# Projecting the landmark values before the pseudo-inverse, and turning the residual by transposes

**Profile.** The page is one execution under the profiler, slowest core; times in us unless marked ns, Lnnn a source line. Parts: engine busy times, 40 slices in busy tenths (PEclk is TensorE's granted clock), DMA queues, the critical chain, the costliest instruction groups (busy, mean ns, idle before and its releaser), DMA issues.

```text
span 335.5 us, 5855 instructions
## 1 busy us (share of the span) xinstructions
PE 286.6 (85%) x1964; PEld 169.3 (50%) x1964; DVE 165.0 (49%) x423; ACT 145.1 (43%) x329; POOL 56.6 (17%) x63
## 2 busy tenths in 40 slices
PE   7999999999879998899988697787987779677884
PEld 3333333455338898799823556674424432234421
DVE  4462347327784488877663552216123942137620
ACT  2567857508165445456224202110151862426920
POOL 5069345410033000620000003220000000000001
PEclk9999989999997999999997769999997995899969
DMA  5920000000000000000000000000000000000000
GB/s 138 400 87 2 0 3 3 2 0 2 0 1 0 2 2 1 1 0 2 0 0 0 2 0 0 0 1 2 20 15 3 0 0 4 14 18 0 0 0 31
DMA packets 3941, 6.34 MB, mean 19 GB/s; under 512 B 1070, under 2 KB 3374, under 8 KB 3761
## 3 DMA queue, kind: packets, MB, share of 16 engines
q1 hardware_dynamic: 3778, 5.86, 5.3%
q10 hardware_dynamic: 144, 0.22, 0.3%
HBM read 5.82 MB, written 0.26 MB: 18 GB/s over the span
## 4 chain that ended last, share of the span: by engine, by line
PE 59%; DVE 17%; ACT 8%; issue 7%; DMA 5%; SPq 2%; DVEq 1%; ACTq 0%
PE ps L658 6%; PE ps L640 6%; PE ps L524 5%; DMA recB<-rec_b 4%; PE ps L895 4%; PE ps L901 3%; PE ps L1030 2%; PE ps L883 2%; ACT arena L1392 2%; PE ps L1142 2%; DVE rmax L1853 2%; PE ps L1022 1%; PE ps L835 1%; PE ps L756 1%; PE ps L1120 1%
## 5 line engine op out<-in xcount | busy, mean ns | idle before, releaser
L524 PE MATMUL ps<-xC,cstb 128*128 128x512 f32 x102 | 51.0, 644 | 0.0
L524 PEld LDWEIGHTS ps<-xC,cstb 128*128 128x128 f32 x102 | 20.4, 209 | 27.0 <-issue 26.7
L640 PE MATMUL ps<-arena,cstb 32*128 32x512 f32 x128 | 22.6, 633 | 0.9 <-ACT arena L1199 0.6
L502 POOL TENSOR_TENSOR ln_a<-tC,hC 128x512 f32<-128x512 f32 x1 | 1.3, 1266 | 106.3 <-DVE hC L1888 106.3
L493 POOL TENSOR_TENSOR arena<-w32b,cstb 128x1024 f32<-128x1024 f32 x4 | 7.6, 1896 | 64.6 <-PEq L1016 50.8
L1216 ACT ACTIVATE bds<-ps 128x512 f32<-128x512 f32 x29 | 15.6, 598 | 6.1 <-PE ps L640 6.1
L658 PE MATMUL ps<-bds,arena 128*32 128x256 f32 x160 | 17.4, 384 | 0.0
L895 PE MATMUL ps<-arena 128*128 128x160 f32 x96 | 15.3, 307 | 2.3 <-issue 1.2
L1392 ACT ACTIVATE arena<-ps,rmax 128x256 f32<-128x256 f32 x32 | 14.9, 471 | 5.2 <-DVE rmax L1853 5.2
L1149 PE MATMUL ps<-arena,w2c 128*32 128x512 f32 x32 | 13.5, 941 | 1.8 <-ACT arena L1409 1.8
L895 PEld LDWEIGHTS ps<-arena 128*128 128x128 f32 x96 | 13.3, 190 | 3.3 <-DVE arena L1716 1.9
(11 more groups left out here) (427 smaller groups left out, 609.6 us busy)
## 6 DMA issues: line engine op xcount, KB each, us to landing
toepb<-toep SPq DMA_DIRECT2D x1, 1536.0 KB
w32b<-w SPq DMA_DIRECT2D x1, 1225.0 KB
cstb<-cst SPq DMA_DIRECT2D x1, 836.0 KB
recA<-rec_a SPq DMA_DIRECT2D x4, 128.5 KB
w32b<-w SPq DMA_DIRECT2D x1, 288.0 KB, 3.0
w1b<-moe_w SPq DMA_DIRECT2D x1, 264.0 KB
xC<-x SPq DMA_DIRECT2D x1, 256.0 KB, 2.9
w2b<-moe_w SPq DMA_DIRECT2D x1, 256.0 KB
```

The lines of the kernel that those rows point to most:

```text
L524: mm(ps[bank], ident if lhs is None else lhs, xC if rhs is None else rhs, start=True, stop=True)
L640: last = mm(bank_of(item, j), spread[rows, half, :], hats[1 + 4 * kg + bi][rows, :], start=True, stop=True)
```

**Timings so far.**

| what | value |
|---|---|
| time, median of 3 | 334.84 us |
| span of the profiled execution | 335.5 us |
| TensorE matmul busy, whole span | 286.6 us (85%) |
| VectorE, ScalarE, GpSimd busy, whole span | 165.0, 145.1, 56.6 us |
| granted TensorE clock, 108 to 172 us | 1.00 in each stretch read |
| matmuls 128\*32 by 128x256, line 658 | 160 in 17.4 us |
| ScalarE, PSUM to SBUF, 128x512 and 128x256 | 0.60 and 0.38 us |
| VectorE, 128x512 and 128x256 | 0.69 and 0.42 us |

**Computes.**

```python
a1 = softmax(q @ kl.T)            # tokens x landmarks
a2 = softmax(ql @ kl.T)           # landmarks x landmarks
a3 = softmax(ql @ k.T)            # landmarks x tokens
z = pinv(a2)                      # 6 rounds of z = 0.25*z@(13I - xz@(15I - xz@(7I - xz)))
out = a1 @ (z @ (a3 @ v))
out = out + conv1d_over_tokens(v, res_w, 33 taps, one filter per head)
x = x + (out @ w_out + b_out)
```

**Change tried.** The reference's `out @ w_out` is regrouped. The landmark values a3 @ v are formed transposed, and eight matmuls multiply them by w_out ahead of the residual convolution (`w5`; the division by the sum of a3 moves to its copy). The residual convolution no longer comes out reversed, so `transpose` turns it instead of a matmul with a flip matrix, straight from `res`, without GpSimd's staging. The residual times w_out is put into two PSUM banks in round 5, and the attention is accumulated onto it there. VectorE multiplies a1 by its reciprocal sums, a quarter at the head of each of rounds 1 to 4, where GpSimd did so before; a1 is transposed a quarter at a time in rounds 2 to 5. After the rounds there remain z times `w5`, two small copies, the accumulation, two copies, the transposes and the add. The loop of rounds on TensorE and ScalarE is written out. The Toeplitz taps come from the host as a full array.

```diff
@@ TensorE
-                        last = mm(ps[2 + b // 4][:, (b % 4) * P:(b % 4) * P + P], a3T[:, c0:c0 + P],
-                                  V[:, c0:c0 + P], start=(t == 0), stop=(t == PT - 1))
+                        last = mm(ps[2 + b // 4][:, (b % 4) * P:(b % 4) * P + P], V[:, c0:c0 + P],
+                                  a3T[:, c0:c0 + P], start=(t == 0), stop=(t == PT - 1))
...
+            pe.wait_ge(S["w3_ev"], 1)
+            for b in range(B):
+                last = mm(ps[2][:, C * b:C * b + C], w3_bd[:, b, :, :], woutb, start=True, stop=True)
+            last.then_inc(S["w5_mm"], 1)
...
             for t in range(PT):
+                if t:
+                    pe.wait_ge(S["w5_ev"], 1)
                 for h in range(HEADS):
                     for s in range(PT):
-                        col = (1 - t + s) * P
+                        col = (1 + t - s) * P
...
+            def turn(src, count, bank, done):
+                for j in range(BG * PT):
+                    last = tr(ps[bank][:, j * P:j * P + P], src(j), ident)
+                last.then_inc(done, count)
+            attn = (ps[7], ps[5])
+            def meanwhile(it):
+                if 1 <= it <= BI:
+                    bi = it - 1
+                    if it > 2:
+                        pe.wait_ge(S["rT_ev"], it - 2)
+                    turn(lambda j: res[:, ((j % PT) * B + BG * bi + j // PT) * P:][:, 0:P], 1, 4 + it % 2,
+                         S["rT_mm"])
+                if it >= 2:
+                    bi = it - 2
                     pe.wait_ge(S["a1_norm"], bi + 1)
+                    if bi:
+                        pe.wait_ge(S["a1T_ev"], bi)
+                    turn(lambda j: a1[:, 512 * bi + j * P:512 * bi + j * P + P], 1, 6, S["a1T_mm"])
+                if it == PINV - 1:
+                    pe.wait_ge(S["rT_ev"], BI)
+                    for g in range(BG):
+                        for bi in range(BI):
+                            mm(attn[g][32 * bi:32 * bi + 32, 0:N], woutb,
+                               resT[:, 512 * bi + g * N:512 * bi + g * N + N], start=True, stop=False,
+                               skip_group_check=True)
...
             for b in range(B):
                 pe.wait_ge(S["y_bd"], 4 * PINV + 3 + b // 2)
-                last = mm(ps[b // 4][:, (b % 4) * P:(b % 4) * P + P], bdZ[:, b, :, :], w3_bd[:, b, :, :],
-                          start=True, stop=True)
-            last.then_inc(S["w2_mm"], 1)
...
+                if b == 1:
+                    pe.wait_ge(S["a1T_ev"], BI)
+                last = mm(ps[4 + 2 * (b % BG)][:, C * (b // BG):C * (b // BG) + C], bdZ[:, b, :, :],
+                          w5[:, C * b:C * b + C], start=True, stop=True)
+            last.then_inc(S["w4_mm"], 1)
+            for g in range(BG):
+                pe.wait_ge(S["w4_ev"], 2)
+                for bi in range(BI):
                     b = 2 * bi + g
+                    last = mm(attn[g][32 * bi:32 * bi + 32, 0:N], w4[:, C * (g * BI + bi):C * (g * BI + bi) + C],
+                              a1T[:, N * b:N * b + N], start=False, stop=True, skip_group_check=True)
+                last.then_inc(S["ao_mm"], 1)
             for g in range(BG):
+                pe.wait_ge(S["ao_evD"] if g else S["ao_ev"], 1)
@@ VectorE
+            def w5_out():
+                dve.wait_ge(S["w5_mm"], 1)
+                tt_(w5.rearrange("p (b c) -> p b c", b=B), ps[2][:, 0:B * C].rearrange("p (b c) -> p b c", b=B),
+                    small[:, 96:104].unsqueeze(2).to_broadcast([P, B, C]), ALU.mult).then_inc(S["w5_ev"], 1)
...
             with dve.Fori(1, PINV - 1) as it:
+                v = a1.rearrange("p (b r k) -> p b r k", b=BI, k=16)[:, bass.ds(it - 1, 1)]
+                dve.wait_ge(S["a1_sum"], BI)
+                tt_(v, v, sums[:, bass.ds(it - 1, 1)].unsqueeze(3).to_broadcast([P, 1, 32, 16]), ALU.mult
+                    ).then_inc(S["a1_norm"], 1)
                 pinv_step(it, bdY, 0)
...
+            dve.wait_ge(S["w4_mm"], 1)
+            v_.tensor_copy(w4[:, BI * C:B * C], ps[6][:, 0:BI * C]).then_inc(S["w4_ev"], 1)
+            dve.wait_ge(S["ao_mm"], 2)
+            v_.tensor_copy(lnC[:, N:2 * N], ps[5][:, 0:N]).then_inc(S["ao_evD"], 1)
+            dve.wait_ge(S["ao_evD"], 1)
             link(v_.memset(ps[5], 0.0))
-            dve.wait_ge(S["ao_mm"], 2)
+            dve.wait_ge(S["ao_mm"], 3)
@@ GpSimd
-            for bi in range(BI):
-                pool.wait_ge(S["a1_sum"], bi + 1)
-                v = arr3(a1[:, 512 * bi:512 * bi + 512], 16)
-                nc.gpsimd.tensor_tensor(v, v, small[:, 256 + 32 * bi:288 + 32 * bi].unsqueeze(2)
-                                        .to_broadcast([P, 32, 16]), ALU.mult).then_inc(S["a1_norm"], 1)
@@ ScalarE
+                if 1 <= it <= BI:
+                    turned(4 + it % 2, resT, it, S["rT_mm"], S["rT_ev"])
+                if it >= 2:
+                    turned(6, a1T, it - 1, S["a1T_mm"], S["a1T_ev"])
```

More of the change, by code:

```diff
@@ L59 @@
 for _n, _k in (("mask4", BI), ("eye32", C), ("negq", 1), ("par", len(PAR)), ("b_out", C), ("spread", PT * P), ("gather", PT * 32),
-               ("ident", P), ("flip", P), ("mask8", HEADS),
+               ("ident", P), ("mask8", HEADS),
                ("rep16", P), ("mask16", P), ("swap", P), ("dft", PT * 2 * N)):
@@ L65 @@
 CST_EARLY, CST_MID = CST["b_out"][1], CST["gather"][1]
-TOEP_PAD = 512
 REC_A = HID + 4 * C + 1
@@ L78 @@
     "sel_mm", "hat", "hat_sq", "g_mm", "ex_mm", "bank_act", "bank_dve",
-    "sq_pool", "gst", "dcn_mm", "x1_ready",
+    "sq_pool", "dcn_mm", "x1_ready",
     "conv_mm", "bn_ready", "feat", "fft_mm", "cgT_ev", "turned", "swap_mm", "norms", "l2",
@@ L84 @@
     "sim3_mm", "a3_max", "a3_exp", "a3T_mm", "a3T_ev", "w3_mm", "w3_ev", "sim1_mm", "a1_sub", "a1_exp",
-    "a1_norm", "a1_sum", "a1T_mm", "a1T_ev", "res_mm", "res_ev", "a2_sub", "a2_exp", "x_bd", "xT_mm", "xT_ev",
+    "a1_norm", "a1_sum", "w5_mm", "w5_ev", "rT_mm", "rT_ev", "a1T_mm", "a1T_ev", "res_mm", "res_ev", "a2_sub", "a2_exp", "x_bd", "xT_mm", "xT_ev",
     "y0_mm", "z0_set", "v_new", "y_bd", "yy_mm", "yy_ev", "lin_set", "rest_set", "wy_mm", "t_sum",
-    "cr_in", "cr_max", "w2_mm", "w2_ev", "w2_evD",
-    "oT_mm", "oT_ev", "ao_mm", "ao_ev",
+    "cr_in", "cr_max", "w4_mm", "w4_ev",
+    "ao_mm", "ao_ev", "ao_evD",
     "lg_mm", "lg_max", "lg_exp", "topk", "mT_mm", "mT_ev", "pl_mm", "pl_ev", "hid_mm", "hid_ev", "hidT_ev", "eo_mm",
@@ L229, in build @@
         cg = sb("cg", N)
-        qT, kT, V, a1, a1T, a3, a3T, res, oT = (ar(2048 * i, 2048) for i in range(9))
+        qT, kT, V, a1, a1T, a3, a3T, res, resT = (ar(2048 * i, 2048) for i in range(9))
         toepb = sb("toepb", HEADS * 384).rearrange("p (h n) -> p h n", h=HEADS)
@@ L237, in build @@
         bdZ = bdX
-        res_st = scr.rearrange("p (j n) -> p j n", j=BG * PT)
-        w2_bd = kT[:, 0:1024].rearrange("p (b h m) -> p b h m", b=B, h=HEADS)
+        w5, w4 = kT[:, 0:B * C], kT[:, B * C:2 * B * C]
         ql, kl, XM = (sb(n, P).rearrange("p (b m) -> p b m", b=B) for n in ("ql", "kl", "XM"))
@@ L359, in _ @@
             sp.dma_start(w32b[:, W32_EARLY:W32_COLS], w32[:, W32_EARLY:W32_COLS]).then_inc(S["late_in"], 16)
-            sp.dma_start(toepb, bass.AP(tensor=toep.tensor, offset=0, ap=[[1, P], [TOEP_PAD, HEADS], [1, 384]])
-                         ).then_inc(S["late_in"], 16)
+            sp.dma_start(toepb.rearrange("p h n -> p (h n)"), toep).then_inc(S["late_in"], 16)
             sp.dma_start(woutb, w_out).then_inc(S["late_in"], 16)
@@ L468, in _ @@
                                            ).then_inc(S["cr_max"], 1)
[L470 to L478, removed]
-            for bi in range(BI):
-                pool.wait_ge(S["a1_sum"], bi + 1)
-                v = arr3(a1[:, 512 * bi:512 * bi + 512], 16)
-                nc.gpsimd.tensor_tensor(v, v, small[:, 256 + 32 * bi:288 + 32 * bi].unsqueeze(2)
-                                        .to_broadcast([P, 32, 16]), ALU.mult).then_inc(S["a1_norm"], 1)
-            for bi in range(1, BI):
-                pool.wait_ge(S["res_mm"], BI + bi)
-                stage_residual(bi)
             with pool.Fori(0, LAYERS) as l:
@@ L875, in _ @@
             pe.wait_ge(S["late_in"], LATE)
+            pe.wait_ge(S["w3_ev"], 1)
+            for b in range(B):
+                last = mm(ps[2][:, C * b:C * b + C], w3_bd[:, b, :, :], woutb, start=True, stop=True)
+            last.then_inc(S["w5_mm"], 1)
             Vb = V.rearrange("p (b t n) -> p b t n", b=B, t=PT)
             pe.wait_ge(S["y_bd"], 2)
-            pe.wait_ge(S["w3_ev"], 1)
             for t in range(PT):
+                if t:
+                    pe.wait_ge(S["w5_ev"], 1)
                 for h in range(HEADS):
                     for s in range(PT):
-                        col = (1 - t + s) * P
+                        col = (1 + t - s) * P
                         last = mm(ps[2 * t + h // 4][:, (h % 4) * P:(h % 4) * P + P], toepb[:, h, col:col + P],
```

(74 more changed lines are left out.)

**Estimate beforehand.** TensorE was taken to set the pace through the rounds, a serial chain of matmuls and copies behind them. Losing 1.25 us ahead, gaining about 1.1 in the rounds and 4.2 behind was summed as -5.2: 329.6 us, between 327.6 and 331.8.

**Effect.** The changed kernel takes 349.91 us (median of four runs), against 334.54 us before. It is slower; the prediction was 329.6 us, faster, and the time lies far above its range.

The account below looks back on a forecast made before the run.

Parts of the forecast that it names:

- Early w_out products ahead of the rounds: Ahead of the rounds: 16 records push the residual convolution's end by about 1.7 us; half the 1.17 us wait absorbs some; 1.25 lost.
- The six rounds: Pseudo-inverse rounds: removing four VectorE delays gives back some 2.4 us; all told the rounds end about 1.1 us earlier.
- The projection of the residual: In round 5 on TensorE: 16 matmuls at 0.109 us each, about 1.75 us.
- the last round: Round 5: 0.44 us for a transpose and about 1.75 for the projection, instead of 1.75; a loss of 0.45 us.
- VectorE as the new pace of the rounds: Rounds 1 to 4: VectorE, loaded with a1, costs over 1.5 us each; slower by over 1% had 0.04 overall.
- The links behind the rounds: From the end of z times the landmark values to the add to T: about 3.5 us instead of 7.66, gaining 4.2.
- The sum is -5.2 us: Whole kernel: all gains and losses of the changed stage together shorten the time by 5.2 us, to 329.6 us.
- the removal of GpSimd's a1 products: In the rounds: GpSimd's four products held VectorE (line 1716: 1.03 us against 0.42); taking them away gains some 2.4 us.
- A later drop of the clock: Place not given: a later drop of the granted clock, together with VectorE-paced rounds, ends the time at 336 us.

**Why the prediction was wrong.**

The main cause of the slowdown: behind a maximum over all partitions, GpSimd's next tensor-tensor operation is held for about 7 us, and the change left the first product of the linear attention to be that operation, where TensorE waits for it. Before, GpSimd's four products that normalise a1 took the hold under the pseudo-inverse rounds. With one 128 by 4 product put behind the maximum, and nothing else altered, the changed kernel took 327.89 us instead of 349.91 and was 2% faster than the kernel before.

- **Early w_out products ahead of the rounds, forecast at a loss of 1.25 us: right in size, in part by luck.** The sixteen records took 1.71 us, TensorE's wait behind the residual convolution shrank from 1.17 to 0.73, and the first round began 1.35 us later, counted from the end of the a1 scores. The forecast put the wait down to work on a1 and took half of it as used up. The timelines show TensorE waiting for ScalarE's last copy of the residual out of PSUM: before, it came behind an exponential of a1 (128.61, 0.63 us) and started at 129.15; after, it started at 134.38, right behind the convolution, and the 0.73 that are left hold this copy of 0.60 us.
- **The six rounds, forecast 2.4 us shorter: right, with one term too large.** They fell from 31.62 to 28.85 us. With the a1 products alone moved to VectorE they fell by 2.27, so most of the gain is that GpSimd no longer slows VectorE's 128 by 256 product of each quarter (line 1716), which took 1.03 us beside GpSimd's products and 0.42 without. The Trainium skill, in the GPSIMD Engine Reference (1. Specifications), says that GpSimd shares its SBUF interfaces with VectorE and contends with VectorE instructions that read two SBUF inputs; line 1716 is such an instruction, and the trace agrees. The projection of the residual was put at 1.75 us and took 1.00 on the chain, so the last round, forecast to lose 0.45 us by its transposes and projection, gained 0.31 (0.44 and 1.00 against 1.75).
- **VectorE as the new pace of the rounds, named as the way to a slower time: it did not happen.** A full round in the changed kernel takes 4.84 us (143.82 to 148.66), as before, and VectorE was busy for 4.08 of it.
- **The links behind the rounds, forecast 4.2 us shorter: right.** From the end of z times the landmark values to the add to T it went from 7.66 to 3.72 us. In sum the changed stage became 5.44 us shorter; the forecast's terms add up to 5.35, though its sum was written as 5.2.
- **"The sum is -5.2 us", with the removal of GpSimd's a1 products counted only as a gain: this is the step that failed.** It treated those four products as work that costs VectorE time and nothing else. They also took the hold of 6.95 us, which stood in the profile before as idle time ended by "issue" ahead of the first of them, and was put at nothing. Without them the hold fell on the first product of the linear attention: it started at 205.42 us, and TensorE waited 5.5 us. In the kernel before with only these products moved to VectorE, the time was 352.94 us; the regrouping of w_out and the transposes have no part in the loss.
- **A later drop of the clock was mentioned beside the slower rounds, without its cause or its own size.** It is the larger part of the loss. TensorE had nothing to do during the hold, and the four layers behind it ran at a granted clock of 0.50, which is the lower of its two levels, 1.2 GHz, instead of 1.00. With dummy matmuls in that wait, and the hold still there, they ran at 1.00, and the layers took 24.89 us instead of 38.96. So 14.1 us of the linear attention's 19.2 are the clock and 5.1 the wait.

The hold is neither idle time nor paid once. After 69.95 us of idle time the product started at its release, once a small product stood behind the maximum; and with a second maximum behind that small product the hold came back and the time was 347.03 us. In each trace the hold starts at a pair of GpSimd records without operands, MODIFY_POOL_CONFIG, of at most 0.08 us. In the kernel before, the second of the pair stands at 130.58, 6.90 us ahead of the first a1 product. In the changed kernel it stands at 198.45, inside the loop of layers and behind its wait for TensorE, 6.97 us ahead of the held product; so 77 us of idle time did not hide the hold. The later layers have the records again, and their products follow within 0.07 us, so it is not the record itself that takes the time. Ahead of the maximum itself the records stand 12 us or more before its release (at 103.28 in the kernel before), and it starts without a hold. The Trainium skill, in the GPSIMD Engine Reference (2.1 Instruction dispatch), says that GpSimd's kernels can be loaded while a program runs, and that the first call to a freshly loaded one pays about 6 us with no instruction visible in the profile. The traces agree in kind, and nearly in size, with 5.91 us into the second maximum and 6.95 to 7.77 us out of a maximum; that it is a load of code is the page's statement, and the runs show only the hold and what brings it.

**What to carry to other kernels.**

Before taking an instruction off an engine, look at the idle time ahead of it: a gap that ends in "issue" can be a cost that the next instruction of its kind inherits, and it is that place which has to be priced. Where GpSimd must return from a reduction over partitions to tensor-tensor work, try a small such operation right behind the reduction, while nobody waits; here it was worth 22 us. A wait of 5 us on TensorE is to be priced with what the granted clock does behind it, here nearly three times the wait.

**What the runs showed of the hardware that was not expected.**

- Tensor-tensor operations on GpSimd were held 6.95, 7.02 and 7.77 us at their first appearance behind a maximum over all partitions, a second maximum behind such an operation 5.91 us; copies on GpSimd behind the maximum started without a hold.
- The hold starts at the MODIFY_POOL_CONFIG records. They stand in the loop of layers only where no tensor-tensor operation came between the last maximum and the loop; in the kernel before, and with the small product alone behind the maximum, the loop has none.
- A wait of 5.5 to 6.1 us on TensorE, entered at a granted clock of 1.00 in the three runs that had it, was followed by 0.50 for all four layers (about 39 us); the same layers kept 1.00 where they were entered without it (24.89 us).
